# Cross attention over 77 context rows: a new order of the work on four engines, and one head group in four whose maxima VectorE subtracts

**Profile.** The page is one execution under the profiler, slowest core; times in us unless marked ns, Lnnn a source line. Parts: engine busy times, 40 slices in busy tenths (PEclk is TensorE's granted clock), DMA queues, the critical chain, the costliest instruction groups (busy, mean ns, idle before and its releaser), DMA issues. The chain is left out here.

```text
span 677.8 us, 14249 instructions
## 1 busy us (share of the span) xinstructions
PE 621.9 (92%) x4358; PEld 450.9 (67%) x4358; DVE 476.1 (70%) x1299; ACT 446.8 (66%) x1471; POOL 227.7 (34%) x394
## 2 busy tenths in 40 slices
PE   3889999979999999999967999998799989999998
PEld 1557676657467767666844788876466647776688
DVE  3788888977787777889988998999588711222133
ACT  1679999874576776769745999998477763334400
POOL 2325545420122322235655877773123300000000
PEclk9889999989999999999978999999799999999999
DMA  5600000000474846441200000000300000102002
GB/s 144 168 1 2 2 1 1 1 3 1 102 195 103 206 106 154 121 100 40 76 1 0 2 2 2 2 2 3 93 1 1 0 16 32 32 31 62 15 0 63
DMA packets 56241, 32.07 MB, mean 47 GB/s; under 512 B 2290, under 2 KB 54507, under 8 KB 56171
## 3 DMA queue, kind: packets, MB, share of 16 engines
q1 hardware_dynamic: 55451, 30.69, 17.7%
q10 hardware_dynamic: 720, 0.52, 0.3%
HBM read 20.07 MB, written 11.14 MB: 46 GB/s over the span
## 5 line engine op out<-in xcount | busy, mean ns | idle before, releaser
L2218 DVE TENSOR_TENSOR eo<-ex_pE,b 64x512 f32 (+1 forms) x32 | 22.0, 689 | 90.3 <-PE ex_pE L2185 90.1
L1606 POOL TENSOR_TENSOR wide_prob<-wide_prob,wide_rec 128x385 f32<-128x385 f32 (+1 forms) x48 | 42.4, 885 | 121.9 <-DVE wide_rec L1400 121.9
L877 ACT ACTIVATE self_prob<-self_pS,self_mx 128x128 f32<-128x128 f32 x256 | 73.7, 385 | 13.1 <-DVE self_mx L783 11.3
L2201 ACT ACTIVATE ex_hT<-ex_pH,ex_b 128x512 f32<-128x512 f32 x64 | 42.0, 687 | 57.9 <-DVE ex_b L2211 41.4
L600 ACT ACTIVATE cross_prob<-bank,cross_mx 128x77 f32<-128x77 f32 x256 | 63.2, 353 | 4.4 <-DVE cross_mx L524 4.2
L2185 PEld LDWEIGHTS ex_pE<-w,ex_hT 128*128 128x128 f32 x512 | 58.3, 192 | 3.3 <-issue 3.3
L1664 ACT ACTIVATE wide_prob<-wide_prob,wide_mx 128x77 f32<-128x77 f32 x192 | 51.7, 350 | 12.4 <-DVE wide_mx L1392 12.1
L2185 PE MATMUL ex_pE<-w,ex_hT 128*128 128x128 f32 x512 | 58.3, 275 | 0.0
L2174 PE MATMUL ex_pH<-slotsT,w 128*128 (+1 forms) x128 | 56.2, 593 | 1.1 <-DVE slotsT L2074 1.1
L783 DVE TENSOR_REDUCE self_mx<-self_pS 128x4 f32<-128x512 f32 x64 | 43.8, 685 | 18.1 <-PE self_pS L686 18.0
L531 DVE SCALAR_TENSOR_TENSOR cross_p<-bank,cross_p 77x512 f16<-77x512 f32 x64 | 43.6, 682 | 8.4 <-ACT cross_p L607 8.2
(11 more groups left out here) (256 smaller groups left out, 1589.5 us busy)
## 6 DMA issues: line engine op xcount, KB each, us to landing
wide_mixed<-wide_mixed_hbm SPq DMA_DIRECT2D x16, 576.0 KB, 4.3
wide_mixed_hbm<-wide_made SPq DMA_DIRECT2D x10, 512.0 KB
w<-in_L_ffn_w_dram SPq DMA_DIRECT2D x16, 256.0 KB, 2.9
wide_mixed_hbm<-wide_made SPq DMA_DIRECT2D x6, 384.0 KB
x<-in_x_dram SPq DMA_DIRECT2D x4, 256.0 KB, 3.3
out_dram<-cb_res SPq DMA_DIRECT2D x4, 256.0 KB, 2.3
wide_mixed_hbm<-wide_made SPq DMA_DIRECT2D x6, 128.0 KB
wide_mixed_hbm<-wide_made SPq DMA_DIRECT2D x7, 104.0 KB
```

Source lines behind the costliest of these rows:

```text
L877: ins = act.activation(prob[:, g, i, :], SC(v)[:, i, :], ACT.Exp, bias=mx[:, g, i:i + 1])
```

**Timings so far.**

| what | before |
|---|---|
| median of 3 runs (lowest to highest) | 678.28 us (677.54 to 679.77) |
| the profiled execution: its own time, its span | 679.55 us, 677.8 us |
| busy in the span: PE, PEld, DVE, ACT, POOL | 92%, 67%, 70%, 66%, 34% |
| the stage's exponentials: first and last start | 368.9 us, 470.1 us |
| idle of POOL from 390 to 450 us, behind the sums of VectorE (L551) | 7.3 us |
| mean granted TensorE clock | 0.977 |

**Task.**

```python
def _L1_xattn_ref(queries, keys, values, Wq, bq, Wk, bk, Wv, bv, Wo, bo):
    ...
    q = (queries @ Wq + bq).reshape(B, L, N_HEADS, HEAD_DIM).transpose(0, 2, 1, 3)
    k = (keys @ Wk + bk).reshape(B, S, N_HEADS, HEAD_DIM).transpose(0, 2, 1, 3)
    v = (values @ Wv + bv).reshape(B, S, N_HEADS, HEAD_DIM).transpose(0, 2, 1, 3)
    scores = jnp.einsum('bhld,bhsd->bhls', q, k) * SCALE
    weights = jax.nn.softmax(scores, axis=-1)
    out = jnp.einsum('bhls,bhsd->bhld', weights, v)
    out = out.transpose(0, 2, 1, 3).reshape(B, L, D_MODEL)
    out = out @ Wo + bo
    return out
...
x = x + _L1_xattn_ref(_layernorm(x, axis=-1), ctx_1024, ctx_1024, ...)
x = x + _L1_ffn_ref(_layernorm(x, axis=-1), ...)
```

**Modification.** Each engine's loop is written anew, with blocks taken by number (`turn(t - 5, 2)` is group 2 of block t - 5) and 25 steps in the place of 19. For head group 1 of each block, VectorE adds the negated maxima to the scores and writes them to `prob` in SBUF (`less`), and ScalarE makes one exponential of 308 elements a partition in place, where it made four of 77 with a bias. The 26 routing operations come at t = 17 and later, four a step, where they came from t = 12, six a step. In the loading block three semaphores become one. Cut to its core:

```diff
@@ cross_attention @@
-    s = Sems(nc, ctx, "cross", "xn xt xtc proj q km vp vf vx sc mx ex pt pt1 ptc pv red nrm ot otc y res xb")
+    s = Sems(nc, ctx, "cross", "xn xt xtc proj q km vp vf vx sc mx less ex pt pt1 ptc pv red nrm ot otc y res xb")
+    LESS = (1,)
-        N = B + 4
+        N = B + 9
...
         def on_tensor(pe):
...
-            for t in range(1, N):
-                v = NG * (t - 1)
-                turn(v - 2)
-                weigh(v - 4)
-                if valid(t):
-                    query(pe, t)
-                score(pe, v + 2)
-                turn(v - 1)
-                weigh(v - 3)
-                if valid(t):
-                    value(pe, t)
-                score(pe, v + 3)
-                turn(v)
-                weigh(v - 2)
-                if valid(t - 3):
-                    wait(pe, s.nrm, t - 2)
-                    wait(pe, s.vf, min(t + 1, B))
-                    pe.transpose(AT, att[:, :], m.ident[:, :]).then_inc(s.ot, 1)
-                score(pe, v + 4)
-                turn(v + 1)
-                weigh(v - 1)
-                if valid(t + 1):
-                    turn_rows(pe, t + 1)
-                score(pe, v + 5)
-                if valid(t - 3):
-                    wait(pe, s.otc, t - 2)
-                    wait(pe, s.res, t - 3)
-                    if t == 3:
-                        pe.wait_ge(gated.s.res, B // 2)
-                    pe.matmul(Y, attT[:, :], m.wo1[:, :], start=True, stop=True).then_inc(s.y, 1)
+            def turn_outputs(b):
+                wait(pe, s.nrm, b + 1)
+                pe.transpose(AT, att[:, :], m.ident[:, :]).then_inc(s.ot, 1)
+
+            def outputs(b):
+                wait(pe, s.otc, b + 1)
+                wait(pe, s.res, b)
+                if b == 0:
+                    pe.wait_ge(gated.s.res, B // 2)
+                pe.matmul(Y, attT[:, :], m.wo1[:, :], start=True, stop=True).then_inc(s.y, 1)
+
+            for t in range(N):
+                turn(t - 5, 2)
+                more_scores(t - 4, 2)
+                turn(t - 5, 3)
+                if valid(t - 3) and t - 3 > 0:
+                    wait(pe, s.xtc, min(t - 2, B))
+                    query(pe, t - 3)
+                more_scores(t - 4, 3)
+                weigh(t - 5, 0)
+                if valid(t - 7):
+                    outputs(t - 7)
+                weigh(t - 5, 1)
+                if valid(t - 3) and t - 3 > 0:
+                    wait(pe, s.q, min(t - 2, B))
+                    value(pe, t - 3)
+                turn(t - 4, 0)
+                turn(t - 4, 1)
+                if valid(t - 6):
+                    wait(pe, s.vf, min(t - 2, B))
+                    turn_outputs(t - 6)
+                more_scores(t - 3, 0)
+                weigh(t - 5, 2)
+                weigh(t - 5, 3)
+                if valid(t - 2) and t - 2 > 1:
+                    wait(pe, s.otc, min(t - 5, B))
+                    if t < 6:
+                        wait(pe, s.vf, t - 2)
+                    turn_rows(pe, t - 2)
+                more_scores(t - 3, 1)
 
         def on_vector(dve):
...
+            def less(b, g):
+                if valid(b):
+                    v = NG * b + g
+                    wait(dve, s.mx, v + 1)
+                    wait(dve, s.pt, v - 3)
+                    dve.tensor_tensor(prob[:, g, :, :], SC(v), mx[:, v % 2, :].unsqueeze(2).broadcast_to([128, HG, K]),
+                                      ALU.add).then_inc(s.less, 1)
+
...
             def scale(t, i):
 
-                if 2 <= t < 5 and i >= 2:
-                    scale_op(dve, m, "cross", B // 2, B, 4 * (t - 2) + i - 2)
-                    if t == 4 and i == 5:
+                if 7 <= t < 10:
+                    scale_op(dve, m, "cross", B // 2, B, 4 * (t - 7) + i)
+                if t >= 17 and i < 4 and 4 * (t - 17) + i < RMS_OPS:
+                    scale_op(dve, m, "route", 0, B // 2, 4 * (t - 17) + i)
+
+            for t in range(N):
+                if t == 17:
+                    stats_done(dve, m, "cross", B // 2)
+                less(t - 5, 1)
+                top(t - 5, 2)
+                rest(t - 6, 2)
+                scale(t, 0)
+                rest(t - 6, 3)
+                scale(t, 1)
+                if valid(t - 9):
+                    wait(dve, s.res, t - 8)
+                    row_stats(dve, m, "cross", t - 9)
+                if valid(t - 8):
+                    add(t - 8)
+                top(t - 5, 3)
+                if valid(t - 3) and t - 3 > 1:
+                    if t - 3 == B // 2:
                         scale_made(dve, m, "cross", B // 2)
-                if B // 2 + 4 <= t and 6 * (t - B // 2 - 4) + i < RMS_OPS:
-                    scale_op(dve, m, "route", 0, B // 2, 6 * (t - B // 2 - 4) + i)
-
-            for t in range(1, N):
-                v = NG * (t - 1)
-                if t == B // 2 + 4:
-                    stats_done(dve, m, "cross", B // 2)
-                if valid(t - 3):
-                    wait(dve, s.pv, 4 * (t - 2))
-                    wait(dve, s.nrm, t - 3)
-                    dve.reciprocal(rec[:, :], O[:, :, W - 1]).then_inc(s.red, 1)
-                    dve.tensor_reduce(heads(raw[:, :]), O[:, :, 0:3 * DK].rearrange("p h (j w) -> p h w j", j=3), AX.X,
-                                      ALU.add).then_inc(s.red, 1)
-                top(v)
-                scale(t, 0)
-                rest(v - 3)
-                scale(t, 1)
-                top(v + 1)
-                if valid(t + 1):
-                    rows(dve, t + 1)
+                    rows(dve, t - 3)
+                rest(t - 5, 0)
                 scale(t, 2)
-                rest(v - 2)
+                top(t - 4, 0)
+                rest(t - 5, 1)
                 scale(t, 3)
-                top(v + 2)
-                rest(v - 1)
-                scale(t, 4)
-                if valid(t - 4):
-                    wait(dve, s.y, t - 3)
-                    wait(dve, s.xb, t - 3)
-                    dve.tensor_tensor(m.x[:, t - 4, :], m.x[:, t - 4, :], Y, ALU.add).then_inc(s.res, 1)
-                top(v + 3)
-                rest(v)
-                if valid(t - 4):
-                    wait(dve, s.res, t - 3)
-                    row_stats(dve, m, "cross", t - 4)
-                scale(t, 5)
+                top(t - 4, 1)
+                if valid(t - 6):
+                    sums(t - 6)
             scale_made(dve, m, "route", 0)
             stats_done(dve, m, "cross", B)
 
         def on_gpsimd(pool):
-            for t in range(1, N):
-                if valid(t - 3):
-                    wait(pool, s.red, 2 * (t - 2))
-                    wait(pool, s.ot, t - 3)
-                    pool.tensor_tensor(heads(att[:, :]), heads(raw[:, :]), rec[:, :].unsqueeze(2).broadcast_to([128, H, DK]),
-                                       ALU.mult).then_inc(s.nrm, 1)
-                if t < 3:
-                    wait(pool, s.xn, t + 2)
-                if valid(t):
-                    for g in range(NG):
-                        masks(pool, t, g)
-                    pieces(pool, t)
-                    add_bias(pool, t)
+            def norm(b):
+                wait(pool, s.red, 2 * (b + 1))
+                wait(pool, s.ot, b)
+                pool.tensor_tensor(heads(att[:, :]), heads(raw[:, :]), rec[:, :].unsqueeze(2).broadcast_to([128, H, DK]),
+                                   ALU.mult).then_inc(s.nrm, 1)
+
+            for t in range(N):
+                if valid(t - 3) and t - 3 > 0:
+                    add_bias(pool, t - 3)
+                if valid(t - 1) and t - 1 > 0:
+                    masks(pool, t - 1, 1)
+                if valid(t - 1) and t - 1 > 0:
+                    masks(pool, t - 1, 2)
+                if valid(t - 1) and t - 1 > 0:
+                    masks(pool, t - 1, 3)
+                if valid(t - 4):
+                    norm(t - 4)
+                if valid(t - 2) and t - 2 > 0:
+                    pieces(pool, t - 2)
+                if valid(t) and t > 0:
+                    masks(pool, t, 0)
 
         def on_scalar(act):
...
-            def expo(v):
-                if group(v):
+            def expo(b, g):
+                if valid(b):
+                    v = NG * b + g
+                    if g in LESS:
+                        wait(act, s.less, len(LESS) * b + LESS.index(g) + 1)
+                        act.activation(prob[:, g, :, :], prob[:, g, :, :], ACT.Exp).then_inc(s.ex, 1)
+                        return
                     wait(act, s.mx, v + 1)
                     wait(act, s.pt, v - 3)
                     for i in range(HG):
-                        ins = act.activation(prob[:, v % NG, i, :], SC(v)[:, i, :], ACT.Exp, bias=mx[:, v % 2, i:i + 1])
+                        ins = act.activation(prob[:, g, i, :], SC(v)[:, i, :], ACT.Exp, bias=mx[:, v % 2, i:i + 1])
                     ins.then_inc(s.ex, 1)
 
-            def half(v):
-                if group(v):
```

(154 more changed lines are left out.)

**Outcome.** Slower: a run takes 1.3% more time than it did.

| | before | after |
|---|---|---|
| median, its lowest and highest run | 678.26 us (677.54 to 679.77) | 687.47 us (685.88 to 688.85) |
| ratio to before, 95% interval | 1 | 1.0132 (1.0100 to 1.0164) |
| profiled execution: time, span | 679.55 us, 677.8 us | 685.88 us, 684.1 us |
| the stage: start of its first normalisation to that of the next stage's first | 361.78 us to 477.95 us: 116.2 us | 361.07 us to 483.38 us: 122.3 us |

A forecast was written before the change was run, and what follows sets the result against it. The prediction took ScalarE to bound the cross-attention blocks, and VectorE after the change. From 678.3 us it took 4.8 us won over 15.5 steady blocks and added 1.0 us for overfilled VectorE: 674.5 us, range 670.5 to 679.0.

The forecast's parts named there:

- ScalarE sets the step of 6.41 us: Cross-attention blocks: ScalarE, busy 19.27 of 20 us, sets the step; one exponential for four cuts it 6.19 to 5.72 us.
- the slack that the prediction took it to have: Cross-attention blocks: TensorE reads 19.58 of 20 us, but its small matmuls overlap, so it was taken to have some slack.
- VectorE becomes the limit, at 6.10 us a block: Cross-attention blocks: the added subtraction takes VectorE from 5.64 to 6.10 us, so at best 0.31 us a block is won.
- the subtraction overfills VectorE: Blocks still holding statistics operations: VectorE is already at 18.98 of 20 us, so 1 us of the gain is taken off.
- the sum: Whole kernel: 4.8 us won over 15.5 steady blocks, 1.0 us given back, from 678.3 to 674.5 us.
- The way to the other side: Cross-attention: TensorE or VectorE really full, 16 subtractions (7.4 us) displace work, ending at 681 us; slower by over 0.3%: 0.16.

**Why the prediction was wrong.**

The main cause of the slower kernel is that VectorE stands still inside its normalisations while GpSimd makes masks in a row, and the new order brings the two together. Once, at the entry, the normalisation of the second block lasts 5.55 us, as long as eight masks, in place of 1.63 us; in five later blocks it lasts 1.67 to 2.07 us, and the block takes about 8.0 us in place of some 6.4 to 7.3 us before. With one wait put back, which makes GpSimd start the second block's masks only after that block has been normalised, the kernel went from 1.0132 to 1.0015 of the time before. With a second wait in every block, which makes GpSimd start the block's last three masks only after its normalisation, it went to 0.9904 (0.9866 to 0.9942), 671.8 us. Nothing but these waits separates that kernel from the changed one, so the whole loss, and more, hangs on when GpSimd makes its masks. In the two traces the normalisation at the entry became 3.96 us shorter and the five later ones 7.39 us together, 11.35 of the 13.2 us by which the stage became shorter (122.3 to 109.1 us).

The prediction, point by point:

- **"ScalarE sets the step of 6.41 us, and one exponential of 308 elements saves it 0.47 us."** Right, where nothing stalls. In the new order without the subtraction the step is 6.19 us, with ScalarE busy for 30.00 of 30 us; with it, 5.74 us, and the forecast for ScalarE was 5.72. (Its 19.27 of 20 us before, on a step of 6.41 us, are 6.18 and not 6.19, which changes nothing.) The record of the new exponential is 452 ns long, but the next one starts 0.35 us after it (415.62 and 415.97 us), which is the estimate. TensorE had the slack that the prediction took it to have: it did 231 matmuls in 20 us, against 201 before, and the records of its small ones do overlap (before the change eight of 0.17 to 0.18 us start 0.02 to 0.03 us apart, from 412.38 to 412.56 us).
- **"VectorE becomes the limit, at 6.10 us a block."** Too high. In the undisturbed blocks VectorE is busy 29.38 of 30 us, which is 5.62 us a block of 5.74, with the subtraction in it. The forecast added 0.46 us to 5.64 us, and took the record whole, while records of VectorE overlap at their ends (a maximum of 0.46 us is followed 0.38 us later by the next instruction). And 0.27 us of most old blocks was the normalisation standing still behind a mask (0.60 us in place of 0.33). The two make 0.35 of the 0.48 us; the rest is not accounted for. This mistake alone would have made the forecast too slow, not too fast.
- **"Where statistics operations fall among the blocks the subtraction overfills VectorE; I take off 1 us."** This is the step that failed. There the blocks take 8.0 us, not because of the subtraction (without it they take 7.99 to 8.06 us, the kernel 1.0132 of before) but because four small operations hold VectorE back, so that its normalisation begins inside GpSimd's row. With all twelve moved to one place (and the first wait put back), the first three of these steps took 5.54 to 5.75 us. So the term that the sum put at 1 us stands for five blocks that took 1.6 us each more than the old 6.41 us, about 8 us, and had another cause. For the two at the routing operations that trigger was not tested alone.
- **What no step spoke of: the entry.** The old loop of GpSimd had `if t < 3: wait(pool, s.xn, t + 2)`, and the new one has not. The diff shows it, and the prediction passed over it. It kept GpSimd from making eight masks in a row. From the first normalisation to the first sums the stage takes 23.3 us in place of 17.4, of which 3.9 us are the stall (5.55 less 1.63). Of the other 2.0 us, 1.1 us stayed when the one wait was put back (18.5 us) and went when the second was added (17.4 us), so they too are no price of the deeper order. The last 0.9 us are not settled; TensorE's clock may have a part in them. It was granted at 0.81 in the mean from 370 to 390 us (0.63 in the first ten, 1.00 in the next), after TensorE had been busy only 3.69 us of the 10 before; with the wait back it had been busy 7.21 us and the grant was 1.00. No run shows that the one led to the other.
- **The way to the other side, "VectorE is really full, and ends at 681 us".** The side was right, the reason was not. VectorE's 20.00 of 20 us of busy time was standing still, and taking the subtractions out won nothing.

The sum should have had two terms: about 0.68 us won in each undisturbed block (6.42 less 5.74), against the stalls (1.6 us in each of five blocks and 5.9 us at the entry). The first reciprocal to the last shows them cancel: 95.2 us before, 94.9 us after. What was left to see is the entry.

The traces show who is held beside GpSimd: the normalisation, a `tensor_scalar` (0.33 us free, 1.92 us held), and a small `scalar_tensor_tensor` with SBUF inputs (0.15 us free, 0.94 us held), but not the maxima from PSUM (464 ns before and after; in the changed kernel 27 of the stage's 64 begin during a mask and last 0.46 to 0.48 us, like the others). A normalisation that met the start of a row was held for two, three and eight instructions of GpSimd. What holds VectorE is not isolated by a run, as the one edit meant to take the normalisation out of GpSimd's way (127 columns) did not; the runs show that it is held, beside which instructions, and at what price.

**What to carry to other kernels.**

Before two lists of instructions are reordered, look for SBUF operations of VectorE beside rows of GpSimd operations, and read the minimum and the maximum of each: 0.33 and 1.63 us for the same instruction is a stall that the profile counts as busy. A wait that no data needs can be what keeps them apart, and here two such waits turned 1.3% slower into 1.0% faster. An average busy share near 100% does not say that an engine has work; its number of instructions in equal stretches does (47 in 20.00 us against 50 in 19.63 us).

**What the runs showed of the hardware.**

- A normalisation that lasted 0.59 us or more ended 0.07 to 0.10 us after the end of one of GpSimd's masks (once 0.15 us), but not always the next. Where it began just before a row of masks (0.03 to 0.21 us) or in its first mask, it was held to the end of the row: two, three or eight masks (1.63, 1.92, 5.55 us). Where it began in a later mask it was let in after that mask: in the steady blocks of the old order it began in the second of four and lasted 0.60 us (0.39 to 0.41 us in three blocks where it began later in the second or in the third), and with the entry wait put back one that began in the fifth of eight lasted 0.60 us as well. Why is open; no run was made for it.

The old order's quartet, GpSimd and VectorE, from the kernel before:

```profile
412.62 2.67 POOL L429 TENSOR_TENSOR cross_kmask<-ck,headmask_s 128x308 f32<-128x308 f32 x4
...
413.46 0.60 DVE L241 TENSOR_SCALAR cross_xn<-x,mv,rstd 128x128 f32<-128x128 f32 x1
```

- A width of 127 columns in place of 128 changed nothing in this: the pair of instructions was held 5.78 us by the same eight masks.
- A little more work on VectorE can keep a stall coming back. With four statistics operations a block the step stayed at 8.0 us for three blocks running, and the block after the last of them took 5.53 us. With the normalisation in two instructions (0.51 us in place of 0.33) that next block took 8.03 us, and only the one after it was fast (5.72 us).
